# Counting edges by source node: which one-hot is loaded as weights and which is streamed

**Profiler page.** How to read it: one execution, slowest core, us unless ns; L and a number is a source line. 1 busy time by engine, 2 the same in 40 slices (tenths; PEclk the granted TensorE clock), 3 DMA queues, 4 the chain that set the end, 5 groups by cost and what they waited for, 6 DMA issues and landing times. The chain is left out here.

```text
span 8129.7 us, 102399 instructions
## 1 busy us (share of the span) xinstructions
PE 4652.2 (57%) x25123; PEld 3530.3 (43%) x25123; DVE 4362.1 (54%) x14434; ACT 2617.3 (32%) x7316; POOL 4168.0 (51%) x4980
## 2 busy tenths in 40 slices
PE   7676777503334434643444446666666656777786
PEld 6454555302333333533333344344444444555565
DVE  7555655433333335763333336756666664555556
ACT  2344444202222225850000004633333343333333
POOL 0365655536666664355555551066666615555552
PEclk8777766656655567966666667877777766666667
DMA  1333433383111114612222220022222212222221
GB/s 54 96 121 107 121 109 111 81 55 45 45 46 44 46 45 111 163 44 56 59 58 59 57 59 18 12 68 65 67 66 66 65 31 58 54 53 55 54 57 43
DMA packets 834366, 533.68 MB, mean 66 GB/s; under 512 B 588596, under 2 KB 741000, under 8 KB 833416
## 3 DMA queue, kind: packets, MB, share of 16 engines
q1 hardware_dynamic: 702152, 261.57, 14.6%
q0 software_dynamic: 131648, 265.56, 11.6%
HBM read 399.11 MB, written 127.68 MB: 65 GB/s over the span
## 5 line engine op out<-in xcount | busy, mean ns | idle before, releaser
L1367 POOL DMA_INDIRECT l2e_rows<-l_rows,columns x832 | 796.3, 957 | 820.4 <-POOLq L226 362.7
L1367 POOL DMA_INDIRECT spare<-l_rows,k_dst_of x784 | 740.4, 944 | 736.9 <-issue 296.0
L834 POOL DMA_INDIRECT src_records<-sort_rec,sort_idx x784 | 769.5, 982 | 636.2 <-DVEq L727 345.0
L1367 POOL DMA_INDIRECT table<-l_rows,k_dst_of x784 | 740.0, 944 | 641.8 <-DVE l1e_prod L1605 348.3
L1233 POOL DMA_INDIRECT dst_rows<-l0d_out,l0d_idx x832 | 830.0, 998 | 452.7 <-issue 237.4
L887 DVE TENSOR_TENSOR spare<-spare,l1e_pR 128x128 f32 x832 | 238.6, 287 | 872.8 <-DMA l0m_rows<-dst_rows 675.3
L1575 PE MATMUL l1e_pG<-k_weights,table 64*128 64x128 f32 x1568 | 208.3, 407 | 731.4 <-ACT table L1596 590.2
L1192 PE MATMUL l0d_pX<-table,l0d_ohT 128*128 x1664 | 390.9, 402 | 313.1 <-issue 153.7
L2345 PE MATMUL l3e_pH<-table,k_weights 50*128 50x256 f32 x784 | 369.4, 563 | 316.1 <-DMA run_ml<-both 308.1
L1575 PEld LDWEIGHTS l1e_pG<-k_weights,table 64*128 64x128 f32 x1568 | 158.1, 279 | 798.1 <-ACT table L1596 638.1
L1192 PEld LDWEIGHTS l0d_pX<-table,l0d_ohT 128*128 128x128 f32 x1664 | 333.9, 282 | 361.2 <-issue 361.1
(11 more groups left out here) (413 smaller groups left out, 13313.7 us busy)
## 6 DMA issues: line engine op xcount, KB each, us to landing
l0m_rows<-dst_rows SPq DMA_DIRECT2D x196, 264.0 KB, 2.8
sort_rows<-lo_rows SPq DMA_DIRECT2D x196, 256.0 KB
sort_rec<-rec SPq DMA_DIRECT2D x98, 472.0 KB
l2e_lrow<-dst_local SPq DMA_DIRECT2D x208, 128.0 KB
table<-src_records SPq DMA_DIRECT2D x196, 128.0 KB
table<-src_records SPq DMA_DIRECT2D x196, 100.0 KB
dst_rows<-l0d_out,l0d_idx POOLq DMA_INDIRECT x832
l2e_rows<-l_rows,columns POOLq DMA_INDIRECT x832
```

The lines of the kernel that those rows point to most:

```text
L834: e.indirect_dma_start(kn.by_src_rec[:, :], bass.IndirectOffsetOnAxis(ap=r["idx"][:, st.quad, j:j + 1], axis=0), r["rec"][:, st.quad, j, : ...
L1367: e.indirect_dma_start(r["rows"][:, i % ring, j, 0:width], None, table[:, :], bass.IndirectOffsetOnAxis(ap=columns[:, i * G + j:i * G + j ...
```

**Old kernel.**

- three runs: 8131.81, 8165.78, 8175.95 us
- profiled execution, its own time: 8131.5 us
- span of its profile: 8129.7 us
- busy in the span: TensorE, weight loads, VectorE, ScalarE, GpSimd: 4652.2, 3530.3, 4362.1, 2617.3, 4168.0 us
- stage `front`: first one-hot to its last instruction: 20.4 to about 193 us
- granted TensorE clock, mean of the span: 0.70

**Task.**

```python
edge_index = jnp.stack([src, dst])
h = relu(layernorm(x)); x = x + L0(h, edge_index)                    # attention, softmax over edges of a source
h = relu(layernorm(x)); x = x + L1(h, edge_attr_64, src, dst)
h = relu(layernorm(x)); x = x + L2(h, edge_index, edge_weight)
h = relu(layernorm(x)); x = x + L3(h, edge_index, edge_attr_3, edge_attr_50)
```

**Patch.** In the products for the source key the operands change places: the 49 columns of the high one-hot are the weights and the 128 columns of the low one-hot are streamed. The sum in PSUM is then count[high, low], 49 x 128 in place of 128 x 49. VectorE copies it to SBUF (`by_block`) after the last step, TensorE transposes it into another part of the same bank, and VectorE copies the result to `count` where the old copy wrote. Two semaphores order this.

```diff
             ch(e.tensor_copy(kn.tile_counts[:, :].rearrange("p (t b) -> p b t", b=NB),
                              r["hd"][:, 0:GT * NB].rearrange("p (b t) -> p b t", t=GT)))
-            ch(e.tensor_copy(kn.count[:, 1, :], r["hs"][:, 0:NB]))
+            e.tensor_copy(r["by_block"][:, :], r["hs"][0:NB, 0:P]).then_inc(r["counted"], 1)
             e.wait_ge(r["s_ok"], NB)
...
                 ch(e.tensor_copy(kn.sjt[:, part, :, :], rest))
+                if part == 1:
+                    e.wait_ge(r["count_turned"], 1)
+                    ch(e.tensor_copy(kn.count[:, 1, :], r["hs"][:, P:P + NB]))
...
                     for j in range(GT):
-                        e.matmul(r["hs"][:, 0:NB], r["los"][:, i % 2, :, j], r["hi"][:, i % 2, 1, :, j],
+                        e.matmul(r["hs"][0:NB, 0:P], r["hi"][:, i % 2, 1, :, j], r["los"][:, i % 2, :, j],
                                  start=(i == 0 and j == 0), stop=(i == n - 1 and j == GT - 1), skip_group_check=True)
...
+            e.wait_ge(r["counted"], 1)
+            e.transpose(r["hs"][:, P:P + NB], r["by_block"][:, :], kn.ident[0:NB, 0:NB]).then_inc(r["count_turned"], 1)
```

More of the change, by code:

```diff
@@ L536, in front @@
                  ("shift", [P, NB], F32), ("rest", [P, HEADS, NB], F32), ("sum", [P, 3], F32),
-                 ("sij", [P, NB * 2 * HEADS], F32), ("to_row", [P, 2 * P], F16)],
-          sems=["zero_ok", "zeroed", "var_ok", "std", "scales", "hot", "pe", "normed", "turned", "hT_ok",
+                 ("sij", [P, NB * 2 * HEADS], F32), ("to_row", [P, 2 * P], F16), ("by_block", [NB, P], F32)],
+          sems=["counted", "count_turned", "zero_ok", "zeroed", "var_ok", "std", "scales", "hot", "pe", "normed", "turned", "hT_ok",
                 "lin_ok", "xl_ok", "xl_turned", "xlT_ok", "att_ok", "s_ok"])
```

**Estimate beforehand.** The prediction took TensorE to bound the counting stage from 58 us, with VectorE's own work next. It weighed 8 us lost, a 21 us cap on gains and tenths for the turn, without an explicit sum: 8,170 us, between 8,130 and 8,210.

**After the run.** New time over old: 1.0166, so slower.

The change made the kernel slower: 8293.38 us, the median of eight runs (8273.66 to 8310.05), against 8155.58 us for the kernel before (eight runs, 8131.81 to 8175.95). The ratio is 1.0166, with a 95% interval from 1.0145 to 1.0187; the medians are 137.8 us apart.

What follows compares the result with a forecast made beforehand.

Steps and rivals of the forecast that it cites:

- The stage is bound by TensorE and VectorE waits for it: Counting stage, 20 to 190 us: TensorE busy almost without a gap from 58 us; VectorE waits 20.6 us for it.
- After the exchange a pair costs 107 ns, 12 ns more than before, 8 us in all: Source-key products at 1.2 GHz: 128 streamed columns need 107 ns against 95, times 8 times about 85 bound steps.
- If all of the 95 ns were the 49 columns at their stride, 128 would take 248 ns, and the kernel about 8,285 us: Source-key products, streamed at a stride of eight elements: 153 ns more times 784 pairs, 120 us; slower by over 0.5%: 0.11.
- The load hides behind the stream: Weight loads, judged from the next stage: pairs loading 128 and streaming 128 columns took 55 ns, the load hidden.
- The turn of the count adds some tenths of a microsecond: End of the counting stage: a copy, a transpose and a second copy add some tenths of a microsecond.
- Even free products could win only 21 us: Counting stage: products costing nothing give back about 21 us, 0.25% of the whole; then VectorE's own work is the limit.

**Why the prediction was wrong, and where it was right.**

In each of the 98 steps of the counting stage TensorE works through eight products for the source key, each a pair of weight load and stream, and one 392-column product for the destination key, here called the count product. The kernel was forecast to take 8,170 us, unchanged within noise; it took 8293.38, a ratio of 1.0166. The main cause: the change streams 128 columns per product instead of 49, and these columns lie 16 bytes apart, at 1.94 ns each. A pair of load and stream took 249 ns instead of 95, which is about 121 us in 784 pairs, and the stage ended 142.6 us later. With the operands still exchanged but the streamed columns 8 bytes apart, a pair took 137 ns and the stage ended 126.9 us earlier. The pairs give 87 us of that; the other products were shorter in that run as well (count product 349 ns on average instead of 508), and whether the closer columns brought that about is not shown.

- *The stage is bound by TensorE and VectorE waits for it:* right. VectorE's wait rose from 20.6 to 159.2 us while its own instructions stayed at 692 and 559 ns.
- *After the exchange a pair costs 107 ns, 12 ns more than before, 8 us in all:* this step failed. A pair cost 249 ns, 154 more than before. The 107 ns scaled the pairs of another stage, 55 ns for 128 columns, to 1.2 GHz and took that lower bound for the cost; it left the price of the stride, eight elements (16 bytes) between streamed columns, to a rival. TensorE did run at its slower rate, as assumed (all 98 count products took about 0.51 us), but that rate did not set the pair. Only with the stream side by side and 128 columns loaded did a pair come near both forecast figures, 107 and 55 ns: 109 ns early in the stage and 69 later. The trace of before held a hint. The eight products took 0.76 us where the count product behind them took 0.50, and 0.73 where it took 0.35, so TensorE's rate was not what set them. A step of the second kind (start us, us):

```profile
127.10 0.91 PE L496 MATMUL front_hs<-front_hi,front_los 128*128 128x49 f16 x8
...
127.83 0.35 PE L498 MATMUL front_hd<-front_hi,front_to_row 128*128 128x392 f16 x1
```

- *If all of the 95 ns were the 49 columns at their stride, 128 would take 248 ns, and the kernel about 8,285 us:* this was given as the strongest way to slower, with slower at 0.11. A pair measured 249 ns, and the kernel lost 137.8 us beside the 120 reckoned. The hint above spoke for it. That those 95 ns were indeed the stream was shown on the kernel before: with its 49 columns 8 bytes apart, and the load untouched, a pair took 58 to 65 ns.
- *The load hides behind the stream:* true for 128 columns, not quite for 49. The first load of a step starts together with its product when 49 columns are loaded, and 0.30 us ahead of it when 128 are. With 128 columns loaded and the stream still 16 bytes apart, the stage ended 24 us earlier, so the narrow load is the smaller part of the loss, about a sixth. The stream is most of the other 118 us (with 128 columns loaded the eight products took 1.87 us against 0.76 before, 109 us in 98 steps). What is left, some 10 us, was not taken apart; in the changed kernel the other products of the stage were busy 24 us longer (count products 42.4 to 49.8 us, those of the first layer woven in between 78.1 to 95.1).
- *The turn of the count adds some tenths of a microsecond:* right, 0.2 us.
- *Even free products could win only 21 us:* in the stage that bound held. With the streamed columns of the kernel before 8 bytes apart VectorE's wait fell to 4.7 us and the stage ended 15.0 us earlier. The total gained 25 to 55 us, more than the bound, and the part beyond the stage stays unexplained.

The Trainium skill, page "SBUF — State Buffer", section "Door 1: The DMA port swizzle", says that SBUF has cachelines of 16 bytes, that each access crossing to a new line pays a penalty, and that at least two hits a line are needed to cover it. The runs agree on the penalty: one 16-bit column to a line cost 1.94 ns, two to a line 1.07 ns (137 / 128). That two hits are enough they do not bear out: with 49 columns loaded and a count product of 0.34 us, a pair took 137 ns with two columns to a line and 110 with the columns side by side. The Trainium skill, page "TensorE: Matmul & The Clock Gate", section "Weight-path perf modes — Fast Weight Load (FWL) and DoubleRow", says that the fast weight load is on when the number of weights is 128 and the type is not fp32. The 24 us that came back with 128 loaded columns fit that; that this mode is the reason is not shown by itself.

**What to carry to other kernels.**

Before choosing which operand to stream, look at how its columns lie in memory: a streamed 16-bit column 16 bytes from the next cost 1.94 ns here, and in the kernel before nearly the same (1.86, 0.73 us for eight products of 49 columns) where TensorE ran at its faster rate. So stream the operand with fewer such columns, or lay them closer together: 8 bytes apart a column cost 1.07 ns. In the kernel before, with its 49 streamed columns 8 bytes apart, that alone ended the stage 15.0 us earlier. A load of fewer columns is not cheaper by itself: 49 loaded columns cost 24 us more than 128 here.

**What the runs showed of the hardware that was not expected.**

- The cost of the strided stream does not follow TensorE's rate. In the kernel before the eight products took 0.73 us where the 392-column product behind them took 0.35, and 0.76 us where it took 0.50. With 128 columns streamed side by side and 128 loaded they did follow it: 0.55 and 0.87. For 128 columns 16 bytes apart only the slower rate was seen.
- In both kernels that streamed 128 columns 16 bytes apart, with 49 columns loaded and with 128, all 98 count products took about 0.51 us; with the streamed columns 8 bytes apart 93 of 98 took about 0.34, at a granted clock of 0.99 (2.4 GHz) from 58 to 183 us, and in the kernel before 45 took about 0.35. With one trace of each, it is not shown that the slow stream keeps TensorE at the lower level. The granted clock does not settle it: the view shows 1.00 in the stage of the changed kernel, but the first clock record of its trace lies behind the stage, which ends at 336.1 us; so the length of an unchanged product is the safer reading.
- 128 weight columns read 16 bytes apart did not hold a pair above 69 ns (109 where the count product was long) once the stream lay side by side, although 128 streamed columns at that stride took 234.
